# Three pairs of zero matmuls in place of six at the head of PE's program

## The chip, the cores and the metric

The kernel runs on all 8 cores of one Trainium2 chip, with two dies of four cores (0 to 3 and 4 to 7). The batch of 32 sequences is divided: each core computes four of them on its own, with its own copy of every weight, and the cores exchange nothing. The time is that of the slowest core, in microseconds (us), measured on the device.

## What is computed

Two transformer layers over `x` (32 x 128 x 256, fp32), each a cross-attention and a feed-forward part with a tanh gate. Part a is a retention (decay mask, rotary tables), part b a mixture of eight experts with top 2 per token, part c an attention with 16 heads, part d/e a head attention whose projections are mixed from four experts with top 2 per sequence.

```python
x = x + jnp.tanh(g_xattn[0]) * _L0_xattn_ref(_layernorm(x, axis=-1), ctx_1024, ctx_1024, L0_xattn_Wq, L0_xattn_Wk, L0_xattn_Wv)
x = x + jnp.tanh(g_ffn[0]) * _L0_ffn_ref(_layernorm(x, axis=-1), L0_ffn_Wg, L0_ffn_bg, L0_ffn_We, L0_ffn_be)
x = x + jnp.tanh(g_xattn[1]) * _L1_xattn_ref(ctx_1024, _layernorm(x, axis=-1), ctx_1024, L1_xattn_Wk, ...)
x = x + jnp.tanh(g_ffn[1]) * _L1_ffn_ref(_layernorm(x, axis=-1), L1_ffn_Wq, ...)

# _L0_xattn_ref, the first part that runs
q = jnp.einsum('ble,de->bld', query, Wq)
k = jnp.einsum('ble,de->bld', key, Wk)
v = jnp.einsum('ble,de->bld', value, Wv)
q = _xpos(q, 0, False)
k = _xpos(k, 0, True)
retention = jnp.einsum('bqd,bkd->bqk', q, k) * mask[None, :, :]
out = jnp.einsum('bqk,bkv->bqv', retention, v)
```

## The kernel before

Every operation is a step with a name and the number of its sequence, such as `a_k.0`: the keys of part a of sequence 0. The table `SCHEDULE` (lines 65 to 113) lists the steps of each of the five engines in order, written out by hand; each engine runs its list in that order, and semaphores between the engines hold a step until its inputs are there. A step of PE writes into one of eight PSUM banks, given by the table `BANK`.

All input lies in one tensor and comes in 18 loads, issued by SP in the order of its own list: `x0`, `ctx0`, `x1`, `turn`, `x2`, `q`, `x3`, `v`, then the weights of the later parts. The load `ctx0` brings the context of sequence 0 and the weights `wk0`; `x1` and `x2` bring sequence and context of 1 and 2; `q` brings `wq0` and a rotary table; `v` brings `wv0`. All of it goes into the tile that the profile calls `held`.

PE's list begins with the steps `idle.0` to `idle.5`. Each of them multiplies the tile `nothing` (128 x 128, set to zero by DVE's first instruction, `warm.0`, line 621) by itself, twice (`IDLE = 2`), into bank 7; nobody reads the result, and no later step waits for it (`claim`, line 1014). Only `idle.0` waits, for the tile to be zeroed. A step `idle` is thus a pair of matmuls; the profile shows each fp32 matmul as two records, so that six steps are 24 records.

Behind them stand the first real blocks of PE:

- `a_k.0` (line 1032): eight records, waits for the load `ctx0`; `a_k.1`, `a_k.2`, `a_k.3` are the same with `x1`, `x2`, `x3`
- `a_tr.0`, `a_tr.1`: two transposes each of the normalized sequence, which ACT then copies into `a_t`
- `a_q.0`, `a_q.1`: eight records each, wait for the load `q` and for `a_t`
- `a_r.0`, `a_v.0` and so on: retention products and values

The order on PE is `a_k.0 a_tr.0 a_k.1 a_k.2 a_tr.1 a_q.0 a_q.1 a_k.3 a_r.0 a_v.0 a_v.1`, and so on through four sequences and all parts. In the profile all plain products have line 950, transposes line 955.

Of the kernel before, what the change touches and what calls it, by code (L numbers as in the profile page):

```python
# [63 lines left out]

SCHEDULE = {
    "pe": """
        idle.0 idle.1 idle.2 idle.3 idle.4 idle.5 a_k.0 a_tr.0 a_k.1 a_k.2 a_tr.1 a_q.0 a_q.1 a_k.3 a_r.0 a_v.0 a_v.1 a_r.1 a_tr.2
        a_tr.3 a_o.0 a_o.1 a_q.2 a_v.2 a_v.3 a_q.3 c_k.0 b_tr.0 b_tr.1 c_k.1 b_g.0 b_g.1 c_k.2 a_r.2 a_r.3 b_m1.0 a_o.2 a_o.3 b_w.0
        b_w.1 b_m0.0 b_be.0 b_be.1 b_m2.0 b_m3.0 b_tr.2 b_tr.3 b_m0.1 b_g.2 b_g.3 b_m2.1 b_m1.1 b_m1.2 b_m3.1 c_tr.0 b_w.2 b_m0.2
        c_q.0 b_w.3 b_be.2 b_m2.2 c_s.0 c_tr.1 b_be.3 b_m1.3 c_q.1 b_m3.2 c_s.1 c_mt.0 b_m0.3 c_ua.0 c_ub.0 b_m2.3 c_mt.1 b_m3.3  # L70
# [1204 lines left out]
```

## Time and profile before

| | us |
|---|---|
| median of 3 runs | 127.07 (127.01 to 127.57) |
| the profiled execution, whole time | 128.5 |
| its span on the slowest core (core 1) | 126.7 |
| spans of the eight cores | 125.5 to 126.7 |
| PE busy | 116.5 (92% of the span) |
| DVE busy | 99.4 (78%) |
| ACT busy | 56.1 (44%) |
| POOL busy | 38.7 (31%) |

The profile is of one execution, core by core. The whole time of an execution holds some 1.8 us around the span of its slowest core. "Granted clock" is the share of TensorE's full clock that the chip let through in a stretch. The loads run until about 35 us, with the DMA engines fully busy; the zero matmuls run from 1 us on. The chain that ended last goes 65% over PE, 14% over DVE and 7% over DMA.

### The profile page before, as it was taken

To read this page: it belongs to the slowest core of one execution; us is meant where nothing else is said; L and a number is where in the kernel's file an instruction comes from. 1 tells how busy PE (TensorE), PEld (TensorE's weight loads), DVE (VectorE), ACT (ScalarE), POOL (GpSimd) and SP (SyncE) were. 2 spreads that over 40 slices of the span, in tenths; PEclk is the share of its full clock that TensorE was granted. 3 is DMA by queue.
4 is the path that set the end of the run, shared out by engine and by line. 5 is a ranking of instruction groups with operands and counts; after the bars stand their busy time and mean duration, and the time that the engine had idled before them with its cause. 6 is when DMAs were issued, how large, how long until landed. Compare 5 with 4: busy or idle time off the path is not lost.

```text
span 126.7 us, 3590 instructions; the slowest of 8 cores (125.5 to 126.7 us)
## 1 busy us (share of the span) xinstructions
PE 116.5 (92%) x1264; PEld 97.2 (77%) x1264; DVE 99.4 (78%) x321; ACT 56.1 (44%) x152; POOL 38.7 (31%) x77
## 2 busy tenths in 40 slices
PE   6977999999999989999999998899996999979891
PEld 6866998998888768776878877687785988667660
DVE  0345999579989996989895999798897979994671
ACT  4011092375520136110717646364575688539800
POOL 0226789500192016000718601706080001000240
PEclk9999988888999999999999999999999999999999
DMA  3999999999810000000000000000000000000022
GB/s 82 202 278 294 302 321 319 359 349 357 287 59 5 0 3 5 0 0 0 5 5 0 0 5 0 5 3 0 0 5 0 0 5 10 0 0 5 0 83 83
DMA packets 3185, 10.89 MB, mean 86 GB/s; under 512 B 352, under 2 KB 1120, under 8 KB 2912
## 3 DMA queue, kind: packets, MB, share of 16 engines
q1 hardware_dynamic: 3168, 10.67, 27.1%
q8 instruction: 10, 0.16, 0.5%
q14 instruction: 7, 0.06, 0.2%
HBM read 10.14 MB, written 0.52 MB: 84 GB/s over the span
## 4 chain that ended last, share of the span: by engine, by line
PE 65%; DVE 14%; issue 8%; DMA 7%; SPq 2%; DVEq 1%; POOL 1%; ACT 0%
PE bank L950 40%; PE bank L983 7%; DMA held<-data 7%; PE bank L993 6%; PE bank L1010 6%; DVE held L760 3%; PE bank L955 3%; PE bank L1000 2%; SPq L319 2%; PE bank L1123 1%; DVE held L606 1%; DVE b_wt L738 1%; DVE e_ty L788 1%; DVEq L301 1%; DVE e_smx L767 1%
## 5 line engine op out<-in xcount | busy, mean ns | idle before, releaser
L452 ACT ACTIVATE held<-bank 128x512 f32<-128x512 f32 x32 | 16.7, 607 | 11.0 <-PE bank L1000 10.8
L760 DVE SCALAR_TENSOR_TENSOR held<-bank,b_wt,held 128x256 f32<-128x256 f32 x32 | 15.3, 480 | 1.5 <-PE bank L950 0.2
L950 PE MATMUL bank<-held 128*128 128x128 f32 (+1 forms) x80 | 13.5, 315 | 1.5 <-DMA held<-data 1.5
L950 PEld LDWEIGHTS bank<-held 128*128 128x128 f32 x80 | 11.5, 204 | 2.2 <-DMA held<-data 1.8
L950 PE MATMUL bank<-we_h,b_th 128*128 128x512 f32 x32 | 11.6, 445 | 0.0
L950 PE MATMUL bank<-we_h,b_tl 128*128 128x512 f32 x32 | 10.2, 398 | 0.0
L767 DVE TENSOR_REDUCE c_smx<-bank 128x4 f32<-128x512 f32 x16 | 10.1, 680 | 0.1
L950 PE MATMUL bank<-we_l,b_th 128*128 128x512 f32 x32 | 10.1, 397 | 0.0
L767 DVE TENSOR_REDUCE e_smx<-bank 128x4 f32<-128x512 f32 x16 | 10.0, 679 | 0.1
L942 DVE SCALAR_TENSOR_TENSOR d_wx<-held,d_e 128x512 f32 x12 | 8.7, 741 | 1.8 <-issue 0.9
L950 PE MATMUL bank<-d_t,d_wx 128*128 128x128 f32 x64 | 8.9, 284 | 0.0
L417 POOL TENSOR_TENSOR e_zy<-e_ty,e_rz 128x128 f32<-128x128 f32 x4 | 1.5, 402 | 22.9 <-DVE e_rz L794 22.9
L950 PEld LDWEIGHTS bank<-d_t,d_wx 128*128 128x128 f32 x64 | 7.7, 192 | 0.4 <-issue 0.3
L370 POOL TENSOR_TENSOR c_rstd<-c_mv,held 128x1 f32<-128x1 f32 x4 | 0.8, 206 | 22.2 <-DVE c_mv L654 22.2
L950 PEld LDWEIGHTS bank<-we_h,b_tl 128*128 128x128 f32 x32 | 6.1, 192 | 1.4
L950 PEld LDWEIGHTS bank<-we_l,b_th 128*128 128x128 f32 x32 | 6.1, 190 | 1.5
L474 ACT ACTIVATE e_km<-bank,d_bx,d_sc 128x128 f32<-128x128 f32 x16 | 6.0, 456 | 2.0 <-PE bank L950 2.0
L647 DVE BATCH_NORM_STATS2 a_stats<-held 128x6 f32<-128x256 f32 x4 | 1.7, 427 | 6.2 <-DMA held<-data 6.2
L474 ACT ACTIVATE c_km<-bank,held 128x128 f32<-128x128 f32 x16 | 6.0, 468 | 0.5 <-PE bank L950 0.5
L950 PEld LDWEIGHTS bank<-we_h,b_th 128*128 128x128 f32 x32 | 5.4, 196 | 1.0 <-issue 0.4
L993 PE MATMUL bank<-e_qt,e_km 32*128 32x128 f32 x128 | 4.7, 282 | 1.6 <-ACT e_mxt L445 0.7
L950 PE MATMUL bank<-nothing 128*128 128x128 f32 x24 | 5.1, 408 | 1.0 <-DVE nothing L621 1.0
(168 smaller groups left out, 273.6 us busy)
## 6 DMA issues: line engine op xcount, KB each, us to landing
held<-data SPq DMA_DIRECT2D x1, 3072.0 KB, 26.2
held<-data SPq DMA_DIRECT2D x4, 512.0 KB, 11.7
held<-data SPq DMA_DIRECT2D x5, 256.0 KB, 9.1
held<-data SPq DMA_DIRECT2D x3, 384.0 KB, 8.7
held<-data SPq DMA_DIRECT2D x1, 1024.0 KB, 16.0
held<-data SPq DMA_DIRECT2D x1, 640.0 KB, 27.1
out<-e_out SPq DMA_DIRECT2D x4, 128.0 KB, 1.7
held<-data SPq DMA_DIRECT2D x1, 320.0 KB, 6.0
```

The lines of the kernel that those rows point to most:

```text
L319: sp.dma_start(held[:, at:end], data_in[:, at:end]).then_inc(sem[f"loaded_{name}"], 16)
L452: nc.scalar.activation(pt[s][g][:, :, :], tiles(psum(f"{s}_u{g}", t)), ACT.Exp).then_inc(sem[f"{s}_u.free"], 1)
L474: last = nc.scalar.activation(dst[:, m, odd], psum(step, t)[:, m * P:(m + 1) * P], ACT.Identity, bias=bk[:, odd, m:m + 1], scale=scale[:, ...
L760: nc.vector.scalar_tensor_tensor(stream[t], psum(s[:4], t)[:, i * D:(i + 1) * D], b_wt[now][:, e:e + 1], stream[t], ALU.mult, ALU.add).the ...
L767: nc.vector.tensor_reduce(mx[k][now][:, GH * g:GH * (g + 1)], tiles(psum(f"{k}_s{g}", t)), axis=AX.X, op=ALU.max, negate=True).then_inc(se ...
L942: nc.vector.scalar_tensor_tensor(d_wx[:, j], expert(chosen[t][1], j), d_e[now][:, 0:1], expert(chosen[t][0], j), ALU.mult, ALU.add).then_i ...
L950: return nc.tensor.matmul(dst, lhs, rhs, start=k == 0, stop=k == last)
L955: ins = nc.tensor.transpose(dst[:, m], part, ident)
L983: ins = nc.tensor.matmul(psum(f"{s}_s{g}", t)[:, m * D:(m + 1) * D], qt[s][t % TWO][rows(g), m], keys[rows(g), m].rearrange("p o k -> p (o ...
L993: nc.tensor.matmul(psum(f"{s}_u{g}", t)[:, j * P:(j + 1) * P], keys[rows(g), j // 2, j % 2], qt[s][t % TWO][rows(g), j // 2], start=j == 0 ...
L1000: ins = nc.tensor.matmul(psum(f"{s}_u{g}", t)[:, j * P:(j + 1) * P], sel[rows(g), j], mxt[s][rows(g), :], start=False, stop=j == GH - 1, t ...
L1010: ins = nc.tensor.matmul(psum(product, t)[rows(g), n * P:(n + 1) * P], values[:, h], pt[s][g][:, j], start=True, stop=True, tile_position= ...
```

## The change

Three names leave PE's list in `SCHEDULE`. The entry of `idle` in `BANK` keeps its six numbers, of which three are then unused, and nothing else differs.

```diff
 SCHEDULE = {
     "pe": """
-        idle.0 idle.1 idle.2 idle.3 idle.4 idle.5 a_k.0 a_tr.0 a_k.1 a_k.2 a_tr.1 a_q.0 a_q.1 a_k.3 a_r.0 a_v.0 a_v.1 a_r.1 a_tr.2
+        idle.0 idle.1 idle.2 a_k.0 a_tr.0 a_k.1 a_k.2 a_tr.1 a_q.0 a_q.1 a_k.3 a_r.0 a_v.0 a_v.1 a_r.1 a_tr.2
```

On PE, at the start of its program, the difference between the two orders is this; `nothing` is the tile of zeros, the row behind it is `a_k.0`, then `a_tr.0`.

```order
 L947 UNCONDITIONAL_BRANCH
-L950 MATMUL bank<-nothing 128x128 x12
+L950 MATMUL bank<-nothing 128x128 x6
 L950 MATMUL bank<-held 128x128 x4
 L955 MATMUL bank<-held,a_xn 128x128 x2
```

Six matmuls, 12 records of the profile, are gone; every other row of PE and of the other four engines stands as it stood.

## Rows read from the trace of the kernel before

**Rows 1.** The spans of the cores, and the mean granted clock of each.

```profile
core 1: 126.7 us, clock 0.978
core 2: 125.7 us, clock 0.977
core 3: 126.6 us, clock 0.974
core 4: 125.8 us, clock 0.990
...
core 7: 125.5 us, clock 0.993
```

**Rows 2.** The chain that ended last, core 1: start, length, what.

```profile
...
3.04 8.68 DMA held<-data
...
11.77 5.57 PE bank L950 x40
...
17.84 6.36 PE bank L950 x36
...
24.72 4.29 PE bank L950 x32
```

**Rows 3.** PE's timeline, core 1, then core 3 (7.19, 11.52): start, length, instructions.

```profile
1.04 5.14 PE L950 MATMUL bank<-nothing 128*128 128x128 f32 x24 [1.04 <-DVE nothing L621]
6.57 1.13 PE L950 MATMUL bank<-held 128*128 128x128 f32 x8 [0.38 <-DMA held<-data]
...
9.90 1.16 PE L950 MATMUL bank<-held 128*128 128x128 f32 x8 [1.10 <-DMA held<-data]
...
11.77 2.05 PE L950 MATMUL bank<-a_t,held 128*128 128x128 f32 x16 [0.48 <-DMA held<-data]
...
7.19 1.13 PE L950 MATMUL bank<-held 128*128 128x128 f32 x8 [0.72 <-DMA held<-data]
...
11.52 2.05 PE L950 MATMUL bank<-a_t,held 128*128 128x128 f32 x16 [0.53 <-DMA held<-data]
```

**Rows 4.** PE's timeline, cores 0, 0, 2, 2, 4, 4, 5, 7.

```profile
4.62 1.91 PE L950 MATMUL bank<-nothing 128*128 128x128 f32 x8
...
10.15 1.95 PE L950 MATMUL bank<-a_t,held 128*128 128x128 f32 x16
...
7.59 1.16 PE L950 MATMUL bank<-held 128*128 128x128 f32 x8 [1.04 <-DMA held<-data]
...
10.95 1.95 PE L950 MATMUL bank<-a_t,held 128*128 128x128 f32 x16
...
6.61 1.13 PE L950 MATMUL bank<-held 128*128 128x128 f32 x8 [0.36 <-DMA held<-data]
...
10.88 2.05 PE L950 MATMUL bank<-a_t,held 128*128 128x128 f32 x16 [0.23 <-DMA held<-data]
...
6.32 1.44 PE L950 MATMUL bank<-held 128*128 128x128 f32 x8
...
11.11 2.05 PE L950 MATMUL bank<-a_t,held 128*128 128x128 f32 x16 [0.54 <-DMA held<-data]
```

**Rows 5.** Zero matmuls, core 5, then 2: ns min/median/max, first and last start.

```profile
L950 PE MATMUL bank<-nothing x24: 421/421/582, 1.0 to 6.1; 128*128 128x128 f32 x24
...
L950 PE MATMUL bank<-nothing x24: 274/421/579, 1.0 to 5.2; 128*128 128x128 f32 x24
```

**Rows 6.** PE by half microseconds: length, busy (records), clock; core 2, then core 5.

```profile
4.00:4.50 0.50, 0.50 (x6) 1.00 2.71 123
...
6.50:7.00 0.50, 0.50 (x5) 1.00 0.98 239
7.00:7.50 0.50, 0.50 (x6) 1.00 0.91 250
```

**Rows 7.** PE from 16 to 32 us, same columns, core 3, then core 7.

```profile
16.00:32.00 16.00, 16.00 (x97) 0.82 1.03 339
...
16.00:32.00 16.00, 15.73 (x104) 0.95 1.01 333
```

## The prediction

> **What bounds the kernel now.** I read four views in this order. First the list of cores [rows 1]: the kernel is as late as its latest core, and that is core 1 with 126.7 us, core 3 a tenth before it, the other six between 125.5 and 125.8 us (core 7 and core 4 are the ends). Then the chain that ended last, up to 29 us [rows 2]: behind the issues of the first loads nothing but a transfer until 11.72 us, and from 11.77 us PE work without a break (two short pieces of transposes stand between the three shown), handed over at 29 us to DVE. So until 11.77 us core 1 is bound by a transfer, and after that by its engines. The transfer is the load `q` (`wq0`), and the block that waits for it is `a_q.0`, whose row in PE's timeline names DMA as what ended the idle time [rows 3]. Third, the timelines of PE on several cores side by side [rows 3, 4]. They show how little gives way after that block: `a_q.0` begins at 11.77 us on core 1, 11.52 on core 3 and 10.95 on core 2, and these cores end at 126.7, 126.6 and 125.7 us [rows 1]. What core 2 is ahead at this block (0.82 us) it is ahead at the end (1.0 us). So a delay of `a_q.0` on the late cores goes into the time nearly whole; a delay of anything before it costs only what it takes beyond the load.
>
> Fourth, the clock. The column for it reads 1.00 already in the first microseconds [rows 6], but the zero matmuls tell otherwise: on core 5 all 24 records (12 fp32 matmuls, two records each) have a median of 421 ns and none is under that, while on core 2 the shortest are 274 ns [rows 5]. The count of records that touch a half microsecond, 5 before and 6 or more after [rows 6], shows when the level changed: on core 2 in the half microsecond from 4.0 us, on core 5 in that from 7.0 us. So PE starts at the lower of its two levels (1.2 GHz), does the zeros at it, and gets 2.4 GHz after 3.0 to 6.1 us of unbroken work (the zeros begin at 1.04 us [rows 3]). On core 5 even the first real block ran partly at the low level, 1.44 us long [rows 4] in place of 1.13. These are the earliest and the latest of the eight cores; I take the moment in between as a matter of luck. Once granted, the clock survives PE's waits for loads, 1.10 us on core 1 [rows 3].
>
> **The change, part by part.** PE loses six fp32 matmuls, twelve records. Nothing else moves on any engine. At the low level a zero record takes 0.213 us: on core 0 eight of them span 1.91 us, of which the last has 0.42 for itself, so (1.91 - 0.42) / 7 [rows 4]. Twelve records are through at about 1.04 + 12 x 0.213 = 3.6 us, where the 24 end near 6.2 us on core 1 [rows 3].
>
> What this removes from the path: nothing on cores 1 and 3, where PE stood idle 0.38 and 0.72 us for the load `ctx0` behind the zeros [rows 3]. On core 5 `a_k.0` followed the zeros with no wait [rows 4], as on three others, and may now start earlier; that gains nothing, since later blocks there wait for transfers, as `a_k.1` of core 2 does for 1.04 us [rows 4], and none of these cores sets the end.
>
> What it adds: PE now stops at 3.6 us, after 2.6 us of work, and no core got the higher clock for less than 3.0 us. It then idles until `ctx0` lands and starts the real work at the low level. I take it that the wait for the higher clock then begins anew, so that it comes 3.0 to 6.1 us after `a_k.0`'s start.
>
> The price of the low level: ahead of `a_q.0` stand `a_k.0`, `a_tr.0`, `a_k.1`, `a_k.2` and `a_tr.1`, 8+2+8+8+2 = 28 records. At the high level a record takes 0.112 us (16 records in 1.95 us, the last with 0.27 for itself, core 0 [rows 4]), together 3.1 us; at the low one 0.213, together 6.0 us. The transfers that split this row today (`a_k.2` waits 1.10 us on core 1 [rows 3]) then wait for nobody, because PE comes later than they do. If the clock rises at time R, what is left shrinks to 0.52 of it.
> - Core 1: 6.57 + 6.0 = 12.6 us at the low level alone, against 11.77. With R in the middle, 6.57 + 4.55 = 11.1, `a_q.0` starts at 11.1 + 0.52 x 1.5 = 11.9: 0.1 us late. With R at 9.6 nothing is lost, with R at 12.7 it is 0.9.
> - Core 3: 7.19 + 6.0 = 13.2 us against 11.52. R in the middle (11.7): 12.5, 1.0 us late. R at 10.2: 0.25; R at 13.3: 1.7.
> - Core 4: 6.61 + 6.0 = 12.6 us against 10.88 [rows 4]. R in the middle: 1.0 us late, so it ends at 126.8; with R at 12.7, at 127.6.
>
> The sum: with every core in the middle, core 1 ends at 126.8 us, core 3 at 126.6 + 1.0 = 127.6, core 4 at 126.8. That is 0.9 us over the 126.7 of before. Between the ends it is 0.2 us (all early, core 3 at 126.85) and 1.6 us (core 3 latest, 128.3). The slowest of eight draws counts, so I go slightly above the middle: +0.95 us. The profiled execution took 128.5 us in all for its span of 126.7, and the runs without a profile have a median of 127.07 us. The difference of 0.95 us is added to the median: **128.0 us**, 0.75% slower.
>
> Does anything absorb it? The load bound is gone after `a_q.0`: the chain runs on PE to 29 us with no DMA in it [rows 2]. A little may be caught up through the clock stage of 0.82 on die 0 (below), which ends by time and not by progress; the late core 1 has its 1.0 us over core 2 at the end all the same.
>
> On this clock the Trainium skill ("TensorE: Matmul & The Clock Gate", Part 1, "What's actually happening") says that the throttled state is the default and activity releases it; rows 5 and 6 agree with it, and the sum rests on the rows. The same section puts the whole cost of the ramp under 1% of a usual kernel's span, which would be under 1.3 us here, against 0.95 by the rows.
>
> **The rivals.**
> *A. No difference.* Three pairs are enough, or the clock comes early in the real work, so that the loads still end last. For it: on core 1 the middle case costs only 0.1 us, since a transfer hides nearly all of 6 us. Against it: 2.6 us of zeros is under the 3.0 us that the earliest core needed, and core 3 and 4 have less cover. It gives 127.1 us.
>
> *B. The clock comes much later.* The real work is broken by waits where `ctx0` lands early: core 2 waits 1.04 us for `x1` after `a_tr.0` [rows 4], and if the clock rises only after work without such a wait, R moves to 7.6 + 6.1 = 13.7 us there and beyond 14 us elsewhere. Each microsecond at the low level beyond `a_q.0` costs 0.48 us. With R at 15.5 us core 3 is 1.7 + 0.48 x 2.3 = 2.8 us late: 129.8 us. Against it: at the low level the blocks grow longer and fill the gaps, and short waits did not take the clock away.
>
> *C. Faster.* From 16 to 32 us the granted clock is 0.82 on core 3 and 0.95 on core 7 [rows 7]. Core 3 was 0.41 us behind core 7 at `a_q.0` (11.52 against 11.11) and 1.1 us at the end: the deeper stage costs die 0 some 0.7 us. If less work in the first 6 us makes that stage begin later or end sooner, up to 0.7 us come back, and this decides where the low clock at the start costs under 0.1 us. It would give 126.4 us. Against it: the stage of [rows 7] lies ten microseconds behind the last zero matmul, and die 1 had the same zeros and a short stage.
>
> The Trainium skill ("TensorE: Matmul & The Clock Gate", Part 1, the note on the peak-current limiter) has zero operands not trip this limit; by that rule taking zeros away gives nothing back, and the time would be the 128.0 us of the sum. Rows of before can't show it.
>
> **How the numbers follow.** Forecast (0.2 to 1.6 us later): 0.74, of which 0.20 lies within 0.5%, since 0.5% is 0.64 us and about what a measurement of this kernel can tell from no change. A: 0.12. B: 0.10. C: 0.04. So slower 0.54 + 0.10 = 0.64, same 0.20 + 0.12 = 0.32, faster 0.04. The range takes the forecast's two ends (127.3 and 128.7 us) and reaches down over A to 127.0 and slightly up to 128.8; it leaves out B, C and a rest of A, below 2 in 10.
>
> **What would show it.** In the profile of the changed kernel: 12 zero records, all with 421 ns; the eight records of `a_k.0` taking about 1.9 us instead of 1.1 us; the waits of `a_k.2` and `a_q.0` for DMA gone on cores 1 and 3; `a_q.0` starting at 12 to 13 us there; the rest of the trace the same, only later. It would be wrong if `a_k.0` runs in 1.1 us, if `a_q.0` still waits for DMA on the latest core, or if the delay at `a_q.0` is not there at the end.

## The result

The changed kernel takes 128.25 us in the median of 22 runs (127.19 to 128.68), the kernel before 127.25 us in 22 runs of the same calls (126.89 to 128.61). The ratio is 1.0065, with a 95% interval of 1.0046 to 1.0085: slower, by 0.6 to 1.1 us. The forecast was 128.0 us and 0.95 us slower. In some executions of several kernels here, the one before among them, the granted clock of one or more pairs of cores falls to 0.81 and stays there to the end, which makes those cores some 11 to 13 us longer; the ratios leave such executions out, and where a kernel had no other, only its other cores are compared.

The list of cores of the changed kernel, against [rows 1]:

```profile
core 0: 124.8 us, clock 0.999
core 1: 126.5 us, clock 1.000
core 2: 124.9 us, clock 1.000
core 3: 125.4 us, clock 0.986
core 4: 126.2 us, clock 1.000
```

By these spans nothing seems to be lost: the slowest core takes 126.5 us, before 126.7. That is a difference of two profiled executions, not of two kernels. The windows of PE tell it (length, busy with records, granted clock); first core 3, then, behind the "...", core 1 from 16 to 32 us:

```profile
4.50:8.00 3.50, 1.38 (x11) 0.99 0.95 227
8.00:11.40 3.40, 3.40 (x16) 0.50 0.99 291
11.40:16.00 4.60, 4.60 (x38) 1.00 0.99 293
...
16.00:32.00 16.00, 15.65 (x105) 1.00 1.01 333
```

From 16 to 32 us this execution had the full clock on every core, where [rows 7] of before show 0.82 on core 3 and 0.95 on core 7. So the later time of `a_q.0` is what must be compared, and then the rest from there. The timeline of PE of the changed kernel, against [rows 3, 4]: first core 1 (five rows), then core 3 (three), then core 4 (two).

```profile
1.04 2.93 PE L950 MATMUL bank<-nothing 128*128 128x128 f32 x12 [1.04 <-DVE nothing L621]
7.06 2.04 PE L950 MATMUL bank<-held 128*128 128x128 f32 x8 [3.10 <-DMA held<-data]
...
9.32 3.34 PE L950 MATMUL bank<-held 128*128 128x128 f32 x16
12.50 0.38 PE L955 MATMUL bank<-held,a_xn 128*128 128x128 f32 x2
12.72 1.95 PE L950 MATMUL bank<-a_t,held 128*128 128x128 f32 x16
...
6.55 1.13 PE L950 MATMUL bank<-held 128*128 128x128 f32 x8 [2.57 <-DMA held<-data]
...
7.97 3.66 PE L950 MATMUL bank<-held 128*128 128x128 f32 x16
...
11.69 1.95 PE L950 MATMUL bank<-a_t,held 128*128 128x128 f32 x16
...
6.42 2.05 PE L950 MATMUL bank<-held 128*128 128x128 f32 x8 [2.45 <-DMA held<-data]
...
12.38 1.84 PE L950 MATMUL bank<-a_t,held 128*128 128x128 f32 x15
```

Core 1 idles 3.10 us behind the zeros and does `a_k.0` in 2.04 us, where it took 1.13. `a_k.1` and `a_k.2` are now one piece with no wait between them, and `a_q.0` follows `a_tr.1` with no wait for its load. It begins at 12.72 us, 0.95 us later than before. Core 4 is the same case. Core 3 and core 7 show something else: `a_k.0` of core 3 has the full clock (1.13 us), and the 16 records behind it take 3.66 us. The windows say why: a granted clock of 0.50 from 8.0 to 11.4 us.

From one execution to the next the loads land at other times too: on core 1 `ctx0` landed 0.5 us later here than before, and `q` 0.75 us earlier. So the cleaner measure is taken within one execution: the start of `a_q.0` less the landing of its own load `q`, which the trace records. On the eight cores of before it is 0.04 to 0.30 us, 0.09 on average. On cores 0 to 7 of the changed kernel it is 0.04, 1.75, 0.04, 0.42, 1.27, 0.89, 0.29 and 0.05 us, 0.59 on average. On three cores the load still covers the low clock; it shows most on cores 1 and 4, where `ctx0` landed at 6.9 and 6.3 us.

The chain that ended last, to 19 us, against [rows 2]:

```profile
1.16 5.77 DMA held<-data
6.93 0.14 issue
7.06 2.04 PE bank L950 x8
9.11 0.43 PE bank L955 x2
9.53 3.13 PE bank L950 x16
12.67 0.22 PE bank L955 x2
12.89 5.32 PE bank L950 x40
18.23 0.04 DVE a_ret L683
```

The transfer on the chain is now `ctx0` (ended 6.93 us), not `q` (11.72 us), and from 7.06 to 18.2 us it is PE without a break. The load `q` dropped off the path: PE at the low clock took its place. Behind 18.2 us the chain goes over DVE, where before it stayed on PE until 29 us [rows 2]. That does not come from the change: in the profile of the kernel with double width (below), which had the full clock too, DVE has the chain from 17.3 us on. The long stretch of PE in [rows 2] goes with the clock of 0.82 that PE had in that execution.

### The profile page after: what moved, and what is told of

Its sections match the earlier page's. It is cut to its first block, busy times and chain, and to the rows that moved or that the text cites. A ratio compares the mean times of both kernels' runs of the same rounds, so it can differ in the third digit from the quotient of the medians.

```text
span 126.5 us, 3566 instructions; the slowest of 8 cores (124.7 to 126.5 us)
## 1 busy us (share of the span) xinstructions
PE 114.5 (91%) x1252; PEld 94.9 (75%) x1252; DVE 99.3 (79%) x321; ACT 56.3 (45%) x152; POOL 38.8 (31%) x77
## 4 chain that ended last, share of the span: by engine, by line
PE 62%; DVE 19%; issue 8%; DMA 5%; POOL 2%; DVEq 1%; SPq 0%; ACT 0%
PE bank L950 37%; PE bank L983 7%; PE bank L993 6%; PE bank L1010 6%; DMA held<-data 5%; DVE held L760 3%; PE bank L955 3%; PE bank L1000 2%; DVE we_l L637 2%; DVE held L606 1%; POOL b_rstd L370 1%; PE bank L1123 1%; POOL b_rstd L374 1%; DVE c_yt L816 1%; DVE e_ty L788 1%
## 5 line engine op out<-in xcount | busy, mean ns | idle before, releaser
L950 PE MATMUL bank<-held 128*128 128x128 f32 (+1 forms) x80 | 14.5, 338 | 3.1 <-DMA held<-data 3.1
L950 PEld LDWEIGHTS bank<-held 128*128 128x128 f32 x80 | 12.9, 231 | 3.7 <-DMA held<-data 3.4
L445 ACT ACTIVATE a_t<-bank 128x256 f32<-128x256 f32 x4 | 1.5, 381 | 10.5 <-PE bank L955 10.5
L993 PEld LDWEIGHTS bank<-e_qt,e_km 32*128 32x128 f32 x128 | 4.0, 186 | 2.2 <-DVE e_smx L767 1.2
## 6 DMA issues: line engine op xcount, KB each, us to landing
out<-e_out SPq DMA_DIRECT2D x4, 128.0 KB, 1.7
```

The source lines that it names most:

```text
L950: return nc.tensor.matmul(dst, lhs, rhs, start=k == 0, stop=k == last)
L993: nc.tensor.matmul(psum(f"{s}_u{g}", t)[:, j * P:(j + 1) * P], keys[rows(g), j // 2, j % 2], qt[s][t % TWO][rows(g), j // 2], start=j == 0 ...
```

## The experiments

All of them change only what stands ahead of `a_q.0`. "Cores" is the mean span of the cores with a mean clock of 0.96 or more, over all executions of a run. That is the full clock but on chip C, where nearly all cores have a stage of 0.81 that ends by itself and a mean clock of 0.95 to 0.98. The before beside it ran in the same call on the same chip; the four chips are called A to D, and each was used in one call. The chips of the first 22 runs are not on record.

| kernel | chip | cores, us | before | ratio of times (95%) |
|---|---|---|---|---|
| the changed one, first 22 runs |  | 125.47 | | 1.0065 (1.0046 to 1.0085) |
| no pair | A | 125.74 | 124.91 | none; median 139.74 us |
| three late pairs | A | 125.02 | 124.91 | none; median 138.67 us |
| three pairs of double width | A | 124.90 | 124.91 | 0.9995 (0.998 to 1.001) |
| six, and two ahead of `a_q.0` | A | 125.29 | 124.91 | 1.000 (0.997 to 1.003) |
| the changed one again | B | 125.49 | 125.15 | 1.0041 (1.001 to 1.0073) |
| four pairs | B | 125.22 | 125.15 | 1.0026 (0.999 to 1.0062) |
| one pair | B | 125.69 | 125.15 | 1.0076 (1.0044 to 1.0109) |
| six late pairs | B | 125.92 | 125.15 | none; median 140.77 us |
| one, then three late | C | 126.26 | 126.15 | 0.9993 (0.9968 to 1.0019) |
| nine pairs | C | 126.38 | 126.15 | 0.9988 (0.9962 to 1.0014) |
| three late pairs again | D | 125.00 | 125.01 | 0.9989 (0.9969 to 1.0009) |
| one, then three late, again | D | 125.01 | 125.01 | 1.0007 (0.9983 to 1.003) |

**No zero matmuls at all.**

```diff
-        idle.0 idle.1 idle.2 idle.3 idle.4 idle.5 a_k.0 a_tr.0
+        a_k.0 a_tr.0
```

> The kernel before without any of its six pairs of zero matmuls; it still computes everything. Theory (what counts is whether PE works without a pause into its first real block): three pairs that end 2 to 3 us ahead of that block buy nothing, so no pair at all costs the same as three, +0.8 to +1.2 us over before, with a_k.0 at the low level on all eight cores and a_q.0 at 11 to 13 us. Rival (each pair buys its share of the warm-up): twice the loss of three pairs, about +2 us.

Its cores at the full clock (28 of 64) lie 0.83 us above before. The theory's 0.8 to 1.2 us was meant for the time, and that is not known: no execution had all eight cores at the full clock. The changed kernel's cores lie 0.34 us above before in the call where both ran on one chip (B). So none does not cost the same as three, as the theory had it; the ratio of the two is nearer to the rival's "twice the loss", though not its 2 us. Three pairs buy a part. What nobody expected is in the other 36 cores, below.

**One pair, four pairs, and the changed kernel on the same chip.**

```diff
-        idle.0 idle.1 idle.2 idle.3 idle.4 idle.5 a_k.0 a_tr.0
+        idle.0 a_k.0 a_tr.0
```

(with `idle.0 idle.1 idle.2 idle.3` for four)

> One pair of zero matmuls at the front, through at 1.9 us. Theory on the time: like none, cores at the full clock +0.8 us on average over before. On the stage of 0.81 that lasts to the end, seen in every execution without zeros and with three late pairs, never with three early ones. Theory S (PE standing idle through its first 3 us brings it): one early pair is enough to keep it away, no core at 0.83. Rival N (the number of early zero matmuls counts): it is there in most executions, on two to six cores with spans over 135 us.

> The kernel with four pairs of zero matmuls at the front. They end at 1.04 + 16 x 0.213 = 4.5 us, after 3.4 us of work. Theory: the cores that in the profile of before got the higher clock by 4.5 us (three of eight) get it here too, but then stand idle for ctx0 and some lose it again; so about as late as with three pairs on the others: a core takes +0.3 to +0.6 us on average, the slowest of eight +0.7 to +1.1 us. Rival (each pair buys its share): a third of the loss is gone, +0.65 us.

> The changed kernel itself once more, for its cores to be compared with those of the other runs of this call. Theory (pause before the real work): a core at the full clock to its end takes 0.5 to 0.6 us longer than before on average (125.5 against 124.9 us), the slowest of eight 1.0 us; the granted clock stays at 1.00 from 13 us on. Rival (the stage of 0.81 that lasted to the end on some cores without zero matmuls or with late ones comes with any pause of PE ahead of its real work): cores at a mean clock of 0.83 and a span over 135 us in most executions here too.

One pair costs 0.54 us a core, three 0.34 us, four 0.07 us. All three expectations were too high: 0.8 for one pair, 0.5 to 0.6 for three (and 1.0 for the slowest core, where the medians have 0.67 and the ratio 0.5), 0.3 to 0.6 for four. Neither reading holds as it was put. The loss is not the same up to the point where the zeros reach `a_k.0`. By equal shares from one pair to six, three would lose 0.33 us and four 0.22: three fit, four do not, since by the scatter of the executions their 0.07 is good to 0.12 us. Two more pairs than one win 0.20 and the fourth 0.27, each good to some 0.15 us, so the steps themselves are not told apart. The four pairs end at 4.8 us at the low clock, where the load `ctx0` of the earlier core of a pair is about to land, so that on half of the cores there is next to no pause. In time the slowest core decides: for four pairs +0.3 us by the medians (127.85 against 127.56), where the theory had 0.7 to 1.1.

Core 3 above is a case of its own. In the list of cores a clock of 0.986 marks a core that was granted the clock early, lost it again for 3.4 us and got it back: 34 of 176 cores in the 22 runs of the changed kernel, 21 of 96 in its second set, 22 of 96 with four pairs, 1 of 96 with one. In the changed kernel they end no later than the others (125.34 against 125.47 us for all). With four pairs they carry the whole loss: 125.68 us, where the other 74 cores have 125.09 and before has 125.15. Before itself is not free of it: on chips A and B nine of its 416 cores have the mark (0.987), and in the eight executions without the lasting stage among these it is each time the slowest core, with 126.7 to 127.8 us. No profile of such an execution was taken.

**Three pairs, but late.** The first pair also waits for the load `x0`.

```diff
-        idle.0 idle.1 idle.2 idle.3 idle.4 idle.5 a_k.0 a_tr.0
+        idle.0 idle.1 idle.2 a_k.0 a_tr.0
...
                     if t == 0:
                         pe.wait_ge(sem["warm_ready"], 1)
+                        landed(pe, "x0")
```

> Three pairs of zero matmuls, as in the changed kernel, but the first also waits for the load x0 (3.3 to 3.9 us), so that the row ends near 6 us, where six pairs end now. Theory (the pause costs, not the number): the higher clock comes 3 to 6 us after 3.5 us, at 6.5 to 9.5 us, and most of the loss goes: +0.0 to +0.4 us over before. Rival (the number of zero matmuls counts): as slow as three pairs at the front, +0.8 to +1.0 us.

> Three late pairs again (the first waits for the load x0), now on the same chip as the kernel with one pair ahead of them. Theory S (PE idle through its first 3 us brings the stage of 0.81 that lasts to the end): in most executions two or more cores have a mean clock of 0.83 and a span over 135 us; the others lie 0.1 us above before on average. Rival (it was the chip of that call): none of them.

On chip A the 34 cores at the full clock lie 0.11 us above before. On chip D all 80 were at the full clock, and the time is that of six pairs, ratio 0.9989. The changed kernel has the same number of zeros and loses 0.4 to 0.65%. Here is its counterpart, the timeline of PE on core 1, chip D:

```profile
3.39 2.90 PE L950 MATMUL bank<-nothing 128*128 128x128 f32 x12 [3.39 <-DMA held<-data]
6.09 1.92 PE L950 MATMUL bank<-held 128*128 128x128 f32 x8
7.79 0.63 PE L955 MATMUL bank<-held,a_xn 128*128 128x128 f32 x2
8.22 2.23 PE L950 MATMUL bank<-held 128*128 128x128 f32 x16
...
10.77 2.05 PE L950 MATMUL bank<-a_t,held 128*128 128x128 f32 x16
```

The zeros are no shorter and no more, and `a_k.0` is slow as in the changed kernel (1.92 us). But the clock rises during the next 16 records (2.23 us for them, 3.34 in the changed kernel), and `a_q.0` starts with its load at 10.77 us. On the eight cores it starts 0.04 to 0.26 us behind its load, 0.11 on average (0.08 in the profile from chip A), against 0.59 in the changed kernel and 0.09 before. That is the cleanest evidence for the cause: not how many zeros, but whether work joins them. A late row with a pause of 1 to 3 us behind it was not tried, so joining is not told apart from running later.

**Three pairs of double width.**

```diff
-        ones, nothing = sb("ones", P), sb("nothing", P)
+        ones, nothing = sb("ones", P), sb("nothing", 2 * P)
...
-                        mm(psum(s, t)[:, 0:P], nothing[:, :], nothing[:, :])
+                        mm(psum(s, t)[:, 0:2 * P], nothing[:, 0:P], nothing[:, :])
```

(and three names fewer in the list, as in the changed kernel)

> Three pairs at the front, each matmul with 256 columns in place of 128, so that six instructions keep PE busy as long as the twelve of before, until about 6.2 us. Theory (busy time counts): same as before within 0.3 us, the zeros all at about twice the 421 ns. Rival (the count of instructions matters): +0.8 to +1.0 us.

The rows of the zeros and of the first blocks, core 1:

```profile
1.17 5.49 PE L950 MATMUL bank<-nothing 128*128 128x256 f32 x12 [1.17 <-DVE nothing L621]
6.50 1.47 PE L950 MATMUL bank<-held 128*128 128x128 f32 x8
...
11.49 2.05 PE L950 MATMUL bank<-a_t,held 128*128 128x128 f32 x16 [0.49 <-DMA held<-data]
```

Twelve records keep PE busy for up to the 5.49 us that 24 took, and the time is the same, 0.9995. So it is not the number of instructions that counts. A record has 634 ns, less than twice 421, where the expectation had twice; in the row each still takes (5.49 - 0.63) / 11 = 0.44 us, twice the 0.213 of a narrow one.

**Two more pairs directly ahead of `a_q.0`.** This makes only that block late, at the full clock.

```diff
-        a_k.2 a_tr.1 a_q.0 a_q.1
+        a_k.2 a_tr.1 idle.6 idle.7 a_q.0 a_q.1
```

> The kernel before with two more pairs of zero matmuls (8 records) directly ahead of a_q.0, after a_tr.1. Nothing else changes. At the high level they take 8 x 0.112 = 0.9 us. Theory (a late a_q.0 goes into the time whole): where a_q.0 waits for its load today (0.2 to 0.5 us on most cores), 0.4 to 0.7 us are left, so +0.3 to +0.7 us. Rival (the next 20 us absorb it, by other engines or the clock stage of 0.81): under +0.2 us.

On core 2:

```profile
9.88 0.41 PE L955 MATMUL bank<-held,a_xn 128*128 128x128 f32 x2
10.13 1.06 PE L950 MATMUL bank<-nothing 128*128 128x128 f32 x8
11.02 1.95 PE L950 MATMUL bank<-a_t,held 128*128 128x128 f32 x16
```

The cores end 0.38 us later, inside the theory's span; the times only 0.2 us by the medians (127.49 against 127.3) and not at all by the ratio, with an interval that holds no change. The times alone would not rule out the rival. The cores whose load lands last have the most cover: `a_q.0` is 0.45 us behind its load on core 3, where `q` landed at 11.24 us, and 0.87 us on core 1, where it landed at 10.44. The better evidence for "goes in whole" is worked out from the profiled executions: the span less the start of `a_q.0`. It is 113.7 to 114.2 us on the eight cores of this kernel, 113.7 to 114.0 on those of the changed one, 113.8 to 114.1 with double width, 113.8 to 114.4 with three late pairs on chip D, with starts from 10.3 to 12.7 us. On the execution of before with its stage of 0.81 it is 114.7 to 115.3 on die 0 and 114.4 to 114.9 on die 1. So behind `a_q.0` nothing is caught up, and that stage cost 0.4 to 1.3 us. Nor is `a_q.0` always what counts: on the slowest core of the late kernel (core 2, chip D, 114.4 us) the chain that ended last goes over a later load, which landed at 12.7 us, and then over DVE.

**Nine pairs.**

```diff
-        idle.0 idle.1 idle.2 idle.3 idle.4 idle.5 a_k.0
+        idle.0 idle.1 idle.2 idle.3 idle.4 idle.5 idle.6 idle.7 idle.8 a_k.0
```

> Nine pairs at the front, 36 records. Theory: those behind the 24th run at either level; PE is through with them at 6.2 us at the earliest (clock at 4.1 us) and 8.3 us at the latest (clock at 7.1 us), against a_k.0's start at 5.3 to 7.2 us before. With a_k.0 at 7 to 8.3 us at the full clock, a_q.0 is ready 3.1 us later, 10.1 to 11.4 us, about when its load lands: 0.0 to +0.5 us over before. Rival (more zeros bring the clock earlier and gain): 0.2 us faster than before.

0.9988 (0.9962 to 1.0014), no change: `a_k.0` starts at 6.7 to 7.9 us, at the full clock, and `a_q.0` at 10.6 to 11.8 us as before. There is nothing to win above six: on core 3, the latest, `a_q.0` still waits 0.66 us for its load, and no core starts it more than 0.15 us behind that.

**The stage of 0.81 that lasts.** In the kernels without zeros and with three late pairs, on chip A, it took two to eight cores in each of the eight executions, so that their times are 137.7 to 140.4 us. This led to two more kernels, six late pairs and one pair with three late ones behind it, and to the repeats on chip D.

> All six pairs, but the first also waits for the load x0 (3.4 us), so that they run from 3.5 us to 7.6 to 8.6 us, with no pause before a_k.0. Theory on the time: the higher clock comes at 6.5 to 9.5 us; a_k.0 starts 1.5 us late, a_q.0 at 11.2 to 12 us, +0.3 to +0.9 us on cores at the full clock. On the stage of 0.81 to the end: theory S (PE idle through its first 3 us) has it in most executions, with cores over 135 us; rival N (the number of zeros) has it in none.

> Four pairs: one at the front (1.0 to 1.9 us), then three that wait for the load x0 and run from 3.4 to about 6.2 us, into a_k.0. Theory on the time (work without a pause into the real blocks): the cores come out like those of the three late pairs, +0.1 us over before on average, where four pairs all at the front cost 0.1 to 0.5 us. On the stage of 0.81 to the end: theory S (PE standing idle through its first 3 us brings it) has no core in it, since PE works at 1.04 us; rival L (a row of zeros that starts late brings it) has it in most executions, as with three and six late pairs.

> One pair at the front and three late ones again, same chip as the one before it in this call. Theory S: no core with a span over 135 us, cores 0.0 to 0.2 us above before on average. Rival (late zeros bring the stage, whatever stands ahead): as in the kernel with the three late pairs alone.

Six late pairs had it in 8 executions of 8; one early pair, on the same chip, in none of 12. The other cores of the six late pairs lie 0.77 us above before, as expected (0.3 to 0.9): their zeros end at 7.7 to 9.3 us and hold up `a_k.0`. The one and three late pairs cost 0.11 us a core on chip C and nothing on D. The windows of PE on core 0 with six late pairs show the stage:

```profile
12.00:16.00 4.00, 4.00 (x35) 0.89 0.99 295
16.00:32.00 16.00, 16.00 (x96) 0.81 1.01 332
32.00:80.00 48.00, 48.00 (x387) 0.81 0.07 25
80.00:138.00 58.00, 53.56 (x708) 0.81 0.03 11
```

That looked like theory S, that PE idle in its first 3 us brings the stage. With one pair at the front and three late ones no execution had it either, but on chip C, where before never had it. On chip D, however, the three late pairs alone were free of it in 10 executions of 10, and so was the kernel with one pair ahead of them. Theory S does not hold as a rule. On chips A and B 24 executions of 24 with PE idle at first had the stage, where before had it in 4 of 52 and the kernel with two pairs ahead of `a_q.0` in 1 of 12. Of the 46 executions of the changed kernel and the one with one pair none had it, nor had any on chips C and D. Each chip was used in one call only, so whether it is the chip or something else of the call is open, and so is whether chip C would have shown it with the late pairs alone.

## Why the prediction was right, and where it was not

**The bound before.** Right. `a_q.0`'s start plus 114 us, within 0.4, is the span on every core of the four kernels named above, in whose profiles no stage of 0.81 falls between, and what covers the work ahead of it is the load `q`. What the prediction read behind it, PE as the bound until 29 us, was that one execution's: at the full clock the chain leaves PE at 17 to 18 us, so "the rest of the trace the same" missed.

**The low level ahead of `a_q.0`.** Right in kind on six of eight cores of the profile. The block `a_k.0` takes 2.04 us (forecast 1.9), the clock rises 3.8 to 6.1 us after its start (forecast 3.0 to 6.1), the waits for DMA at `a_k.2` and `a_q.0` are gone on core 1, and `a_q.0` starts at 12.72 us there (forecast 11.8 to 12.7). On core 4 it starts at 12.38 us (12.6 at the low level alone, 11.9 in the middle). On cores 0 and 2, where `ctx0` landed at 4.6 and 4.8 us, the load `q` hides all of it.

**No core got the higher clock for less than 3.0 us of work, so three pairs do not get it.** This step failed on cores 3 and 7: the trace's record of the clock has full clock there from 4.6 us, a microsecond after the last zero had started, half clock from 8.0 us, full clock again from 11.4 us. With it failed the sentence that a clock once granted survives the waits for loads: it did for the waits of up to 1.10 us that were read, not here. In 55 of the 272 cores of the changed kernel's executions the mean clock has this mark. It did not change the sum, because the clock goes again just when the real work begins. The first real block is fast (1.13 us, which the prediction had named as a sign against it), the next ones slow, and `a_q.0` of core 3 starts 5.1 us after `a_k.0`, inside the forecast's 4.6 to 6.0 us. At 11.69 us it is just ahead of the forecast's earliest 11.8, since `ctx0` landed 0.64 us earlier than before.

**The three pairs buy nothing.** The prediction left them no worth; against one pair they win 0.20 us a core, against none, on another chip, some 0.5.

**The sum.** Forecast 0.95 us, by the ratio 0.83 us (0.6 to 1.1), and 0.5 us (0.1 to 0.9) in the second set. The size came out, but not by the cores that the sum names. It gave core 1 only 0.1 us and let core 3 set the time, 1.0 us late; in the profile core 3 is 0.17 us later than before and core 1, the slowest, 0.95 us. When `ctx0` lands on which core, and when the clock rises, is drawn anew in each execution, so the agreement with the middle of the range is in part luck; on average a core loses 0.34 us (set on chip B).

**Absorption.** Next to none, as forecast; the experiments give it the constant of 114 us.

**Rival A** (no difference) did not come, though three pairs give it if they stand next to the work. **Rival B** (the clock much later) did not come either: it rose between 8.6 and 12.2 us on the six slow cores. With one pair it did, on cores 0 and 2 of the profile, at 12.8 and 13.7 us. That is 8.1 and 9.0 us after `a_k.0`'s start, and both cores had waited for `x1` in between (0.82 and 0.52 us), as B has it. There the clock rose after `a_q.0`'s start and the rest took 114.5 and 114.8 us instead of 114.0, about the price that B named. **Rival C** (the deeper clock stage gives back up to 0.7 us) has its stage missing from the changed kernel's profile, as from all its 34 executions. But that is not the change: before, run beside it in the second set, had mean clocks near 1.00 too, and on chip C, which has the stage, it comes with before, with nine pairs and with one and three late ones alike. There it costs a core 1.0 to 1.2 us (126.15 against 124.91 to 125.15 us for before), more than the 0.7 us that was worked out from a difference between two dies which both had part of it.

**The cost of the ramp, and who is slowed.** The Trainium skill ("TensorE: Matmul & The Clock Gate", Part 1, "What's actually happening") puts the cost of the ramp under 1% of a typical kernel's span. The kernel with no zero matmul at all agrees: its cores at the full clock lose 0.83 us against six pairs, 0.7%. The note on the peak-current limiter in the same part of the Trainium skill speaks of a whole die. If the lasting stage is that limiter, which no run shows, the measurement decides otherwise: it also took single pairs, as cores 0 and 1 alone with six late pairs (138.2 and 138.3 us, cores 2 and 3 at 126.5 and 124.9).

## What to carry over

Zero matmuls in front of the first product are worth what they join: at the full clock three that run into the real work do what six from the start do, and three that stop 1 to 3 us before it lose 0.34 us a core of the 0.83 us that six are worth (two chips). A row that starts late is still no safe saving: on chip A it came with the lasting stage and 138.7 us in all executions, on chip D it did not. Before one shortens such a row, the timeline says when the first load lands on the latest and on the earliest core, and the row should reach both. And compare two profiles from a common event on (here the start of `a_q.0`), not by their spans, since a clock stage in one of them can hide the whole difference.

## What was not expected of the hardware

- The column of the granted clock reads 1.00 for the first microseconds, while records of 421 ns (274 at the full clock) show the low level; its record begins with the first rise.
- With three pairs the clock was granted at 4.6 us for a row of zeros that had stopped, and taken back 3.4 us later while the real work had just begun (0.50 from 8.0 to 11.4 us).
- Chips, or the calls that used them, differ: the stage of 0.81 that ends by itself came on chip C in both profiled executions, for 15 to 26 us of the span, and in that of before, for 5 to 15 us, on A, B and D in none; on A and B PE idle through its first 3 us went with a stage of 0.81 to the end in 24 executions of 24. With one call for each chip, chip and call can't be told apart. The cause is open.
